# A six-layer decoder: the second sample's expert gates are turned two steps later, and the quantised attention gets six slots for its exponentials

### Which function is being tuned?

```python
# third sublayer: gated experts, E = 8, M = 176, K = 2
scores = x @ w_gate
topk_scores, topk_idx = jax.lax.top_k(scores, K)
topk_probs = jax.nn.softmax(topk_scores, axis=-1)
gating = jnp.sum(jax.nn.one_hot(topk_idx, E, dtype=topk_probs.dtype) * topk_probs[..., None], axis=-2)
hidden = jax.nn.silu(jnp.einsum('bsd,edm->ebsm', x, w_g)) * jnp.einsum('bsd,edm->ebsm', x, w_u)
expert_out = jnp.einsum('ebsm,emd->ebsd', hidden, w_d)
y = jnp.einsum('bse,ebsd->bsd', gating, expert_out)
...
# fourth sublayer: quantised attention, 16 heads of 8
attn = jnp.einsum('bhnd,bhmd->bhnm', quantize(q), quantize(k))
attn = jax.nn.softmax(quantize(attn * sm_scale), axis=-1)
attn = quantize(attn)
z = jnp.einsum('bhnm,bhmd->bhnd', quantize(attn), quantize(v))
```

### What was edited?

In stage C the second sample's gate transposes stand in step 10 instead of step 8, and TensorE waits for the copied gates (of either sample) ahead of the spread product of a sample's first step instead of ahead of its gate products. In stage D the rings of exponentials, sums, reciprocals and rounded probabilities have six slots instead of four, and their waits reach six units back; the 8-bit ring stays at four. The rounded probabilities move to the last 1536 columns of the shared region.

```diff
+ED_RING = 6
...
-for _i, *_p in ((2, 1, "T"), (3, 1, "gate"), (4, 1, "rank"), (6, 1, "gate2"), (8, 1, "gateT"), (14, 0, "Y")):
+for _i, *_p in ((2, 1, "T"), (3, 1, "gate"), (4, 1, "rank"), (6, 1, "gate2"), (10, 1, "gateT"), (14, 0, "Y")):
     _place("C", _i, "C", *_p)
...
-        dsum = sb("dsum", [P, 4])
-        drin = sb("drin", [P, 4])
+        dsum = sb("dsum", [P, ED_RING])
+        drin = sb("drin", [P, ED_RING])
...
-        Ed = at([P, 4, S], F32)
-        Pb = at([P, 4, S], BF16)
+        Ed = at([P, ED_RING, S], F32)
+        at([P, FA - ED_RING * S], F32)
+        Pb = at([P, ED_RING, S], BF16)
...
                             if m == 0:
                                 pe.wait_ge(rs["f_xl"], s + 1)
-                                pe.wait_ge(rs["piece_free"], NTH["C", s, "gateT"] + 1)
...
                             mm(bank[2 + i % 2][:], wCu_l[:, at], xTh[:, s, :], start=False, stop=True)
+                            if m == 0:
+                                pe.wait_ge(rs["piece_free"], NTH["C", s, "gateT"] + 1)
                             mm(bank[4 + i % 2][:], spread0[:, m * P:m * P + P], GT[:, s, :], start=True,
                                stop=True).then_inc(rs["c_gub"], 1)
...
-                            if j >= 4:
-                                act.wait_ge(rs["d_p4"], j - 3)
-                            av(Ed[:, j % 4, :], y8[:, j % 4, :], ACT.Exp, scale=1.0 / GRID,
-                               accum_out=dsum[:, j % 4:j % 4 + 1]).then_inc(rs["d_exp"], 1)
+                            if j >= ED_RING:
+                                act.wait_ge(rs["d_p4"], j - ED_RING + 1)
+                            av(Ed[:, j % ED_RING, :], y8[:, j % 4, :], ACT.Exp, scale=1.0 / GRID,
+                               accum_out=dsum[:, j % ED_RING:j % ED_RING + 1]).then_inc(rs["d_exp"], 1)
```

VectorE's reciprocal, GpSimd's division and TensorE's transposes take the same ring:

```diff
-                        if j >= 4:
-                            pool.wait_ge(rs["d_pT"], j - 3)
-                        g.tensor_scalar(Pb[:, j % 4, :], Ed[:, j % 4, :], drin[:, j % 4:j % 4 + 1], 8.0,
+                        if j >= ED_RING:
+                            pool.wait_ge(rs["d_pT"], j - ED_RING + 1)
+                        g.tensor_scalar(Pb[:, j % ED_RING, :], Ed[:, j % ED_RING, :], drin[:, j % ED_RING:j % ED_RING + 1], 8.0,
                                         ALU.mult, ALU.add).then_inc(rs["d_p4"], 1)
```

More of the change, by code:

```diff
@@ L929, in _ @@
                             for k in range(T):
-                                last = tr(bf_bank(2 + j % 2)[:, k * P:k * P + P], Pb[:, j % 4, k * P:k * P + P], ident_b)
+                                last = tr(bf_bank(2 + j % 2)[:, k * P:k * P + P], Pb[:, j % ED_RING, k * P:k * P + P], ident_b)
                             last.then_inc(rs["d_pT"], 1)
@@ L1537, in _ @@
                             dve.wait_ge(rs["d_exp"], j + 1)
-                            if j >= 4:
-                                dve.wait_ge(rs["d_p4"], j - 3)
-                            v.reciprocal(drin[:, j % 4:j % 4 + 1], dsum[:, j % 4:j % 4 + 1]).then_inc(rs["d_rin"], 1)
+                            if j >= ED_RING:
+                                dve.wait_ge(rs["d_p4"], j - ED_RING + 1)
+                            v.reciprocal(drin[:, j % ED_RING:j % ED_RING + 1], dsum[:, j % ED_RING:j % ED_RING + 1]).then_inc(rs["d_rin"], 1)
                         if i < 2 * UNITS and i not in ACT_ROUNDS:
```

### What does the profiler show before the change?

The page is one execution under the profiler, slowest core; times in us unless marked ns, Lnnn a source line. Parts: engine busy times, 40 slices in busy tenths (PEclk is TensorE's granted clock), DMA queues, the critical chain, the costliest instruction groups (busy, mean ns, idle before and its releaser), DMA issues.

```text
span 1401.9 us, 22866 instructions
## 1 busy us (share of the span) xinstructions
PE 1235.1 (88%) x6959; PEld 788.6 (56%) x6959; DVE 973.4 (69%) x2613; ACT 818.6 (58%) x1627; POOL 707.5 (50%) x1069
## 2 busy tenths in 40 slices
PE   8899999997777788999889999999977777789997
PEld 3444566764434466777634445667634344667775
DVE  6676554567776657888875765445777866678887
ACT  2554344557876655666535543445579766566664
POOL 3323342356777646565622243313578776565554
PEclk9999999999998889999998999999999988899999
DMA  5000200000000011111100002000000000211111
GB/s 189 1 1 1 78 1 1 1 16 1 2 16 1 2 46 46 46 46 46 48 16 1 1 1 78 1 1 1 16 1 1 16 2 1 60 31 47 52 47 38
DMA packets 18875, 35.00 MB, mean 25 GB/s; under 512 B 1806, under 2 KB 6466, under 8 KB 18626
## 3 DMA queue, kind: packets, MB, share of 16 engines
q1 hardware_dynamic: 18754, 33.54, 7.6%
HBM read 32.48 MB, written 1.05 MB: 24 GB/s over the span
## 4 chain that ended last, share of the span: by engine, by line
PE 60%; POOL 13%; DVE 11%; issue 11%; ACT 5%; POOLq 0%; DVEq 0%; ACTq 0%
POOL shared_acf L1715 7%; PE low_banks L817 4%; PE low_banks L963 4%; PE low_banks L965 3%; PE low_banks L964 3%; PE bank L789 3%; PE bank L776 2%; PE low_banks L905 2%; PE low_banks L903 2%; PE low_banks L904 2%; PE bank L839 2%; PE low_banks L804 2%; PE low_banks L839 2%; PE bank L635 2%; PE bank L849 2%
## 5 line engine op out<-in xcount | busy, mean ns | idle before, releaser
L1715 POOL TENSOR_SCALAR shared_acf<-shared_acf,drin 128x512 bf16<-128x512 f32 x256 | 177.9, 695 | 57.4 <-DVE drin L1540 38.4
L1176 ACT ACTIVATE shared_acf<-shared_bd 128x512 f32<-128x512 int8 x256 | 160.1, 627 | 49.6 <-POOL shared_acf L1715 44.2
L930 PE MATMUL low_banks<-cb,shared_acf 128*128 128x128 bf16 x1024 | 105.9, 230 | 69.7 <-DVE shared_bd L1532 37.6
L930 PEld LDWEIGHTS low_banks<-cb,shared_acf 128*128 128x128 bf16 x1024 | 73.1, 102 | 138.7 <-POOL shared_acf L1715 85.2
L1754 POOL TENSOR_SCALAR hidden_r<-hid_extra 128x512 fp32r<-128x512 f32 x128 | 108.4, 848 | 72.2 <-ACT hid_extra L1190 52.7
L1754 POOL TENSOR_SCALAR hidden_r<-shared_bd 128x512 fp32r<-128x512 f32 x128 | 96.9, 758 | 90.3 <-ACT shared_bd L1190 82.6
L1566 DVE TENSOR_TENSOR hidden_r<-hid_extra,hidden_r 128x512 fp32r<-128x512 f32 x128 | 100.2, 797 | 43.0 <-POOL hidden_r L1754 42.9
L1459 DVE CUSTOM_DVE_ANT_0 low_banks<-low_banks,cb 128x128 f32<-128x128 f32 (+3 forms) x256 | 118.7, 518 | 15.7 <-PE low_banks L736 15.4
L963 PE MATMUL low_banks<-hidden_r,weights_r 128*128 128x512 f32 x256 | 106.6, 416 | 24.8 <-DVE shared_acf L1579 13.4
L1532 DVE COPY shared_bd<-low_banks 128x512 bf16<-128x512 bf16 x256 | 105.3, 414 | 27.6 <-PE low_banks L930 26.1
L1566 DVE TENSOR_TENSOR hidden_r<-shared_bd,hidden_r 128x512 fp32r<-128x512 f32 x128 | 91.0, 711 | 22.5 <-POOL hidden_r L1754 22.5
(11 more groups left out here) (292 smaller groups left out, 3470.1 us busy)
## 6 DMA issues: line engine op xcount, KB each, us to landing
w1F<-in_f_w SPq DMA_DIRECT2D x40, 256.0 KB, 2.7
w2F<-in_f_w SPq DMA_DIRECT2D x40, 256.0 KB, 2.7
masked_v<-in_c_g SPq DMA_DIRECT2D x2, 704.0 KB, 4.1
masked_v<-in_c_u SPq DMA_DIRECT2D x2, 704.0 KB, 5.4
X<-in_x SPq DMA_DIRECT2D x4, 256.0 KB, 3.5
wBk<-in_b_wk SPq DMA_DIRECT2D x1, 1024.0 KB, 10.0
out<-shared_acf SPq DMA_DIRECT2D x4, 256.0 KB, 3.4
cb<-in_const_b SPq DMA_DIRECT2D x1, 864.0 KB, 14.2
```

Of the source, the lines that this page charges most:

```text
L930: last = tr(bf_bank(2 + j % 2)[:, k * P:k * P + P], Pb[:, j % 4, k * P:k * P + P], ident_b)
L1176: av(Ed[:, j % 4, :], y8[:, j % 4, :], ACT.Exp, scale=1.0 / GRID, accum_out=dsum[:, j % 4:j % 4 + 1]).then_inc(rs["d_exp"], 1)
L1715: g.tensor_scalar(Pb[:, j % 4, :], Ed[:, j % 4, :], drin[:, j % 4:j % 4 + 1], 8.0, ALU.mult, ALU.add).then_inc(rs["d_p4"], 1)
```

### How long did it take before?

| | before |
|---|---|
| time, median of 3 runs | 1403.96 us (1400.03 to 1404.54) |
| profiled execution | 1403.64 us, span 1401.9 us |
| busy: TensorE / VectorE / ScalarE / GpSimd | 88% / 69% / 58% / 50% |
| stage C, first round | about 262 to 325 us of the span |
| stage D, first round | about 325 to 482 us of the span |
| busy in 375 to 390 us (15 us of stage D): TensorE / VectorE / ScalarE / GpSimd | 11.74 / 12.38 / 12.84 / 13.28 us |

### What was expected?

The prediction took TensorE to bound the expert stage, broken once per round by a wait for gates, and saw ScalarE idle behind GpSimd in the attention. 1404 - 6.4 - 4 gave about 1394 us, between 1384 and 1400.5.

### What happened to the run time?

Faster: a run takes 1.0% less time than it did.

The changed kernel takes 1387.81 us (median of 4 runs, 1385.32 to 1388.89) against 1404.25 us for the kernel before in the same measurement: a ratio of 0.9895, with a 95% interval of 0.9873 to 0.9917, or 16.4 us less. In the two profiled executions the span falls from 1401.9 to 1387.1 us.

| us, first round / second round | before | after | difference |
|---|---|---|---|
| experts: first gate product to first score product of the attention | 62.86 / 62.43 | 59.44 / 59.86 | -3.42 / -2.57 |
| quantised attention: first score product to last value product | 156.90 / 155.10 | 150.94 / 151.05 | -5.96 / -4.05 |

A forecast was written before the change was run, and what follows sets the result against it.

The forecast's parts named there:

- The experts: Expert stage: turning the second sample's gates two steps later saves about 3.2 us a round, 6.4 us in all.
- 3.00 us stall of TensorE: Expert stage, once per round: TensorE waits for VectorE's gates; with the slow step behind, about 4.7 us.
- a wait for VectorE's hidden product: Expert stage, step 10: up product needs step 8's hidden product, about 287.4, when TensorE would be there near 285.8.
- the danger: Expert stage, step 10: remaining wait drops TensorE's clock, eating 1.7 of 3.2 us; with worthless ScalarE lead, about 1402 us.
- waiting for the gates at the spread product: Expert stage: claimed to bring little, as the copy is short and the first sample's start hangs on something else; no size.
- The attention: Quantised attention: six slots remove most of ScalarE's 44.2 us wait behind GpSimd's division, credited with 4 us.
- The 4 us: Quantised attention: gain from six slots, set at a tenth of ScalarE's idle time.
- GpSimd gets no more work by it: Quantised attention: reciprocals still stand behind VectorE's copies four units back, so ScalarE runs ahead and mostly waits elsewhere.
- the clock out of the expert stage made the attention faster: Follow-up rival, attention: higher clock brings its gain; 1391 us or less with expert part alone, about 1402 with slots alone.
- GpSimd's results needed the slots: Follow-up rival, attention: GpSimd running ahead of TensorE's transposes helps; 1388 us with six result slots, 1398 with four; no chance given.
- ScalarE's lost time counts by itself: Follow-up rival, attention: with VectorE's cast later, GpSimd still runs dry; attention stays 155.2 us, time 1396.5 us; no chance given.
- the 1.5 us a round that were expected: Follow-up theory, attention: VectorE's cast two steps later with four slots removes its 2.66 us wait; time about 1393.5 us.

### Why was the prediction right, and which term was too small?

The forecast was 1394 us, faster, with a range of 1384 to 1400.5 us; the kernel took 1387.8 us against 1404.2. Two things cause the 16.4 us, each shown by a run with its half of the change alone: the moved gates and their wait took the kernel from 1402.3 to 1396.5 us, the six slots from 1402.3 to 1391.7 us. The bigger one, the slots, works by letting ScalarE arrive earlier at work on which VectorE waits, so that VectorE's reciprocals reach GpSimd in time.

The experts were sized well. The forecast counted that turning the second sample's gates two steps later removes a 3.00 us stall of TensorE together with the slow step behind it, that a wait for VectorE's hidden product is left in step 10, and that 3.2 us a round or 6.4 us in all remain. In the traces the stage shortened by 3.4 and 2.6 us, 6.0 in all. The wait that is left measured 1.47 us. It did not pull the clock down: the stretch was granted 1.00 after the change, 0.87 before, so what the forecast named as the danger, that the wait left over drops TensorE's clock again, did not come true.

One remark inside this part was wrong. The forecast said that waiting for the gates at the spread product brings little, because the copy is short. At the old place of the transposes the trace bears this out: the copy ended at 287.01 us, 5.5 us ahead of the second sample's first gate product. Placed in step 10 the transposes stand right ahead of that product, and ScalarE's copy then lies in the way: with the wait put back alone, the expert stage took 60.8 and 60.3 us (one execution) instead of 59.4 and 59.9.

The attention was the mis-sized term: 4 us forecast, 10.0 us in the traces and 10.6 us in the run with the six slots alone. The 4 us were a guess, a tenth of ScalarE's waiting, and not worked out from a chain; that the total still fell into the range is owed to the range's width on the fast side. The step that failed is "GpSimd gets no more work by it". The argument was that GpSimd's reciprocals stand behind the copies of four units back in VectorE's order, whatever ScalarE does, and so only a tenth of ScalarE's 44.2 us of waiting would be saved. For plain units it is true: where nothing but units ran, four and six slots gave the same pace, 7.9 us for eight divisions with two masking products between them. What it left out are the pieces that ScalarE has in its order between the units and on which VectorE waits. ScalarE, held to four exponentials ahead of GpSimd, reached such a piece late; VectorE stood 2.66 us for it in one place and 2.90 us in another, the reciprocals behind it came late, and GpSimd stood 1.66 us (1.08 + 0.29 + 0.29) and 1.88 us (1.29 + 0.29 + 0.30). With six slots GpSimd pauses in neither place; GpSimd's waiting for reciprocals fell from 38.4 to 24.9 us in the whole run. With the expert stage the same in both, GpSimd's last division of the first round comes 4.2 us earlier with six slots than with four, and 4.0 us of them had been won by the 65th of the 128 divisions, at these two places. The first round of the kernel before was 1.8 us longer than that of the kernel with the expert part alone; why was not found, and it lies within the scatter of rounds with four slots (155.1 to 157.6 us).

Two rivals fell, and a third fell at one place. That the clock out of the expert stage made the attention faster: in the changed kernel the attention's first ten us were granted 1.00 in the first round and 0.76 and 0.66 in the second, and it took 150.9 and 151.1 us; with the slots alone it took 148.8 and 151.6 us, with four slots and nothing moved inside the attention never under 155.1. That GpSimd's results needed the slots: with six for them and four for the exponentials, the kernel took 1398.1 us, about as with the expert part alone; the other way round 1388.7 us, as with the whole change. That ScalarE's lost time counts by itself: with four slots and VectorE's cast of the rounded input moved two steps later, ScalarE still waited 45.9 us, yet GpSimd no longer paused at that place and the attention became 0.8 and 0.4 us shorter. That last effect is about half of the 1.5 us a round that were expected, in part because the pause at the next piece grew from 0.90 to 1.26 us, and it does not show in the time (1395.6 us against 1396.5 in another measurement). So the chain from ScalarE's late piece to GpSimd's pause is shown at one place by an experiment; that the weight split, and so the larger part of the 4.2 us, works in the same way is read from the traces, not tested by itself.

### What carries over to other kernels?

A ring of slots can be long enough for the plain loop and too short where extra work is inserted into it, as here: compare the pace with and without the ring's change at such places, and count how many units the engine that carries the inserted work must be ahead for nobody to wait for it. Idle time of an engine that is ahead need not cost anything by itself; ask which instruction of another engine stands behind what it does next. When a piece of work is moved later in an engine's order, move the wait for its result to the first instruction that truly reads it, for the slack that hid it before may be gone.

### What did the runs show of the hardware?

In the expert stage of the kernel before, the 13 us around TensorE's pause of 3.00 us were granted a clock of 0.87, and the step of ten matmuls behind the pause took 3.97 instead of 2.31 us; in the changed kernel, with a pause of 1.47 us, the same stretch was granted 1.00, and the step behind it took 2.40 us. In the attention a granted clock of 0.76 and 0.66 over the first ten us, against 1.00, cost nothing that could be seen: the two rounds of the changed kernel took 151.1 and 150.9 us. GpSimd, not TensorE, set the pace where only units ran: eight divisions and two masking products took 7.9 us, with 0.08 us between them.
